# First attention of a fused eight-core kernel: the last 16 keys' softmax through PSUM, one head earlier

## The chip, the cores and the metric

One Trainium2 chip; the program runs on its 8 cores, each with its own share of the batch. The metric is device time in microseconds of the slowest core. An engine is one of PE (TensorE), DVE (VectorE), ACT (ScalarE), POOL (GpSimd); SP (SyncE) here only issues DMAs.

## What is computed

Two blocks, each a cross-attention and a feed-forward part, over x of 16 x 112 x 512 and a context of 16 x 375 x 256. The change lies in the first cross-attention. It attends to the first 359 context rows and, apart from them, to the last 16 ("dca"), and adds the two results:

```python
y_dca = y[:, -DCA:, :]
y_main = y[:, :-DCA, :]
...
def _attn(q, k, v):
    s = jnp.einsum('bhqd,bhkd->bhqk', q, k) * SCALE
    p = jax.nn.softmax(s, axis=-1)
    return jnp.einsum('bhqk,bhkd->bhqd', p, v)
...
ctx = _attn(qT, k.transpose(0, 2, 1, 3), v.transpose(0, 2, 1, 3))
...
ctx_dca = _attn(qT, k_dca.transpose(0, 2, 1, 3), v_dca.transpose(0, 2, 1, 3))
...
ctx = ctx + DCA_WEIGHT * ctx_dca
return ctx @ Wo + bo
```

There are 16 heads of 32 channels; `DCA_WEIGHT` is 1. Then follow the selection, the second attention and the expert feed-forward, in phases of their own.

## The kernel before

Each core has two batch elements (b = 0, 1), so 32 heads n = 16 b + h, in 8 groups of 4. `phase_attention0` (L151 on) is written out by hand as one instruction stream for each engine; waits on semaphores are the only order between engines, and on one engine everything runs in the order of the text. PE, ACT and DVE each run a loop over b and h, and helpers are put at fixed heads. In turn h:

- PE: `score(n+2)` (L791), the scores of two heads ahead; `pt(n-1)` (L812), three transposes of the probabilities of the head behind; behind the second head of a group `pv` (L797, L831), the values' product of the group before.
- ACT: `exp(n+1)` (L411) and `pt_out(n-1)` (L419), which copies the transposes out.
- DVE: `max_(n+1)` (L545), at the first head of a group `group_sums` (L550), at the third `o_out` (L557, L567), which divides a group's output by its sums. For group 6 (the last but one) `o_out` also adds the share of the last 16 keys (L565).

The last 16 keys of both batch elements and all heads are one small softmax over [112 rows, 32 heads x 16 keys], threaded through the heads of b = 1. All of it in turn: PE scores into the PSUM bank `tbank` (L923, h = 5); DVE `last_shift` (L611, L612, h = 6) subtracts each head's maximum, into `dexp` in SBUF; ACT exponentials of `dexp` in place (L473, h = 7); DVE `last_sums` (L618, L619, h = 9) sums and inverts; DVE `last_probs` (L625, h = 10) multiplies `dexp` in place; PE transposes into `tbank` (L929, h = 11); ACT copies to `pdT` (L476, h = 11); PE `mixes` (L936, h = 12), the values' product, into `tbank` for b = 0 and `wbank` for b = 1; DVE `last_out` (h = 13) adds the bias of the values (`v_cols`) into `oD` (L631, twice) and then adds `oD` to the outputs `oT` that the groups left (L636, twice: all four groups of b = 0, two of b = 1). `D_...` are counts of the semaphores of this side work; `D_OUT` is reached with the first L631.

PE's `out(g, b)` (L844) multiplies `oT` with the output weights: four for b = 0 at h = 14 and 15, four for b = 1 behind the last head. After it, `x_out` adds to x, and all engines meet at a barrier before the next phase.

In a row of the trace a tile has its memory's name: `dexp`, `pdT` and `oD` lie in `a_wq`, `oT` and the keys of the last 16 in `a_wd`; `a_tbank`, `a_w` (wbank), `a_s`, `a_proj`, `a_pt` and `a_o` are PSUM banks. Meanwhile POOL splits the second attention's weights into a high and a low part (L364, L366), all in SBUF.

Of the kernel before, what the change touches and what calls it, by code (L numbers as in the profile page):

```python
# [18 lines left out]
P = 128  # L19
# [133 lines left out]
def phase_attention0(nc, A, pre, ident, neg_half, x_all):  # L153
# [6 lines left out]
    with ExitStack() as ctx:  # L160
# [209 lines left out]
        def _(act):  # L370
# [75 lines left out]
            for b in range(B):  # L446
                for h in range(H):
                    n = b * H + h
                    ahead = b + 1 < B
                    if n < HEADS - 1:  # L450
                        exp(n + 1)
                    if n >= 1:
                        pt_out(n - 1)
                    if ahead:
                        if h in (1, 3, 4, 8):
                            square((1, 3, 4, 8).index(h), b + 1)
                        if h == 5:
                            take_tokens(b + 1)
                        if h in (6, 8, 9):
                            take_values((6, 8, 9).index(h), b + 1)  # L460
                        if h == 5:
                            act.wait_ge(d_by_dve, D_CENTRED)
                            act.activation(sq_d[:, :], raw_d[:, :], ACT.Square, scale=HD0 ** -0.5).then_inc(d_by_act, 1)
                        if h >= 12:
                            chunk(h - 12, b + 1)
                    else:
                        if h == 3:
                            act.wait_ge(d_by_pe, D_KEYS_T)
                            act.activation(kdT[:, :, :], wbank[:, 0:NG * DR].rearrange("p (g s) -> p g s", s=ND), ACT.Identity,
                                           bias=db, scale=dw).then_inc(d_by_act, 1)  # L470
                        if h == 7:
                            act.wait_ge(d_by_dve, D_SHIFTED)
                            act.activation(dexp[:, :], dexp[:, :], ACT.Exp).then_inc(d_by_act, 1)  # L473
                        if h == 11:
                            act.wait_ge(d_by_pe, D_PROBS_T)
                            act.activation(pdT[:, :, :], tbank[:, 0:NG * S].rearrange("p (g s) -> p g s", g=NG), ACT.Copy).then_inc(d_by_act, 1)  # L476
            pt_out(HEADS - 1)
# [2 lines left out]
        def _(dve):  # L480
# [71 lines left out]
            def o_out(i):  # L552
# [9 lines left out]
                if i == GROUPS - 2:  # L562
                    dve.tensor_tensor(o_part[:, :], obank[:, 0:S], rT[:, :], ALU.mult).then_inc(o_done, 1)
                    dve.wait_ge(o_done, i + 1)
                    dve.tensor_tensor(oT[:, b, g, :], o_part[:, :], oD[:, b, g, :], ALU.add).then_inc(oT_ready, 1)  # L565
                    return
                dve.tensor_tensor(oT[:, b, g, :], obank[:, 0:S], rT[:, :], ALU.mult).then_inc(o_done, 1)  # L567
# [47 lines left out]
            def last_sums():  # L615

                dve.wait_ge(d_by_act, D_EXPS)
                link(dve.tensor_reduce(dsum[:, :], dexp[:, :].rearrange("p (h k) -> p h k", k=ND), AXX, ALU.add))  # L618
                link.mark(dve.reciprocal(dsum[:, :], dsum[:, :]))  # L619

            def last_probs():

                link.wait()
                heads = dexp[:, :].rearrange("p (h k) -> p h k", k=ND)
                dve.tensor_tensor(heads, heads, dsum[:, :].unsqueeze(2).broadcast_to(d_heads), ALU.mult).then_inc(d_by_dve, 1)  # L625

            def last_out():

                for b in range(B):
                    dve.wait_ge(d_by_pe, D_MIXES + b)  # L630
                    dve.tensor_tensor(oD[:, b, :, :], (wbank if b else tbank)[:, 0:NG * S].rearrange("p (g s) -> p g s", g=NG),  # L631
                                      v_cols[:, :].unsqueeze(2).broadcast_to([P, NG, S]), ALU.add).then_inc(d_by_dve, 1)
                for b, groups in enumerate((NG, NG // 2)):
                    dve.wait_ge(d_by_dve, D_OUT + b)
                    dve.wait_ge(o_done, b * NG + groups)
                    dve.tensor_tensor(oT[:, b, 0:groups, :], oT[:, b, 0:groups, :], oD[:, b, 0:groups, :], ALU.add).then_inc(oT_ready, 1)  # L636

            dve.memset(rows_wide[0:ROW, :], 0.0).then_inc(rows_loaded, 1)
            centre_key_bias()
# [28 lines left out]
            for b in range(B):  # L668
                for h in range(H):
# [29 lines left out]
                    else:  # L699
                        if h == 4:  # L700
                            last_keys_own()
                        if h == 6:
                            last_shift()
                        if h == 9:
                            last_sums()
                        if h == 10:
                            last_probs()
                        if h == 13:
                            last_out()
            group_sums(GROUPS - 1)  # L710
            x_out(0)
            o_out(GROUPS - 1)
# [4 lines left out]
        def _(pe):  # L717
# [117 lines left out]
            def out(g, b):  # L835
# [3 lines left out]
                else:  # L839
                    pe.wait_ge(oT_ready, max(2, 1 + g) if b else 1)  # L840
                if g == 0:
                    pe.wait_ge(d_by_dve, D_OUT + 1)
                    pe.wait_ge(w_o, 32)
                ins = pe.matmul((tbank if b else wbank)[0:S, :], oT[:, b, g, :], wo[:, g, :], start=g == 0, stop=g == NG - 1)  # L844
                if g == NG - 1:
                    ins.then_inc(wos, 1)
# [33 lines left out]
            for b in range(B):  # L880
                for h in range(H):
# [29 lines left out]
                    else:  # L911
# [6 lines left out]
                        if h == 5:  # L918
# [4 lines left out]
                                    ins = pe.matmul(tbank[0:S, place:place + G * ND], q_all[:, k, g, :],  # L923
                                                    kd_own[:, g * B + k, :, :].rearrange("p j k -> p (j k)"), start=True, stop=True)
                            ins.then_inc(d_by_pe, 1)
                        if h == 11:
                            pe.wait_ge(d_by_dve, D_PROBS)
                            for g in range(NG):
                                ins = pe.transpose(tbank[:, g * S:(g + 1) * S], dexp[:, g * P:(g + 1) * P], ident[0:S, 0:S])  # L929
                            ins.then_inc(d_by_pe, 1)  # L930
                        if h == 12:
                            pe.wait_ge(d_by_act, D_PROBS_OUT)
                            for k in range(B):
                                half = slice(k * G * ND, (k + 1) * G * ND)
# [1360 lines left out]
```

## Time and profile before

| | us |
|---|---|
| median of 3 runs | 371.3 (370.85 to 372.35) |
| profiled execution | 371.04 |
| its span on the slowest core (core 6) | 369.3 |
| span of all cores | 367.0 to 369.3 |
| PE busy in the span | 351.5 (95%) |
| DVE, ACT, POOL busy | 237.9, 195.9, 135.5 |

All rows below are of core 6. Times are from the start of its span; the first attention ends at about 106 us. A timeline's row gives start, length and, in brackets, how long the engine was idle before it and whose work ended that. Rows of one engine can overlap by about a tenth of a microsecond, since an instruction begins while the one before it drains; ends of matmuls are modelled. "x3" means three instructions in one row (a matmul of fp32 appears as more than one).

### The profile page before, as it was taken

To read this page: it belongs to the slowest core of one execution; us is meant where nothing else is said; L and a number is where in the kernel's file an instruction comes from. 1 tells how busy PE (TensorE), PEld (TensorE's weight loads), DVE (VectorE), ACT (ScalarE), POOL (GpSimd) and SP (SyncE) were. 2 spreads that over 40 slices of the span, in tenths; PEclk is the share of its full clock that TensorE was granted. 3 is DMA by queue.
4 is the path that set the end of the run, shared out by engine and by line. 5 is a ranking of instruction groups with operands and counts; after the bars stand their busy time and mean duration, and the time that the engine had idled before them with its cause. 6 is when DMAs were issued, how large, how long until landed. Compare 5 with 4: busy or idle time off the path is not lost. (4 is left out here: it accounts for less than half of the span.)

```text
span 369.3 us, 6296 instructions; the slowest of 8 cores (367.0 to 369.3 us)
## 1 busy us (share of the span) xinstructions
PE 351.5 (95%) x2233; PEld 277.4 (75%) x2233; DVE 237.9 (64%) x525; ACT 195.9 (53%) x639; POOL 135.5 (37%) x170
## 2 busy tenths in 40 slices
PE   8999999998999988989999999999899999999996
PEld 3635556676577767878888878888778889999974
DVE  5565656467547876659776696659567266997600
ACT  2255446866236757658666665558346253675300
POOL 2034485999125463314455473313102022500000
PEclk9999999999999999999999999999999999999999
DMA  7999930000000008200920030100339836000000
GB/s 171 316 238 293 212 60 2 3 0 2 2 1 3 0 2 240 101 2 9 249 87 2 0 114 2 58 0 8 108 99 299 273 97 211 2 0 3 2 24 25
DMA packets 16773, 30.62 MB, mean 83 GB/s; under 512 B 4531, under 2 KB 5171, under 8 KB 16742
## 3 DMA queue, kind: packets, MB, share of 16 engines
q1 hardware_dynamic: 16308, 30.04, 28.6%
q8 instruction: 18, 0.29, 0.3%
q10 hardware_dynamic: 434, 0.18, 0.3%
q14 instruction: 13, 0.11, 0.1%
HBM read 29.75 MB, written 0.46 MB: 82 GB/s over the span
## 5 line engine op out<-in xcount | busy, mean ns | idle before, releaser
L1149 POOL TENSOR_TENSOR a_msq<-a_msq,a_eps 125x4 f32<-125x4 f32 (+1 forms) x32 | 12.0, 376 | 80.5 <-ACT a_squares L1190 80.5
L1151 POOL TENSOR_TENSOR a_root<-a_msq,neg_half 125x4 f32<-125x4 f32 (+1 forms) x32 | 34.7, 1084 | 2.5
L1190 ACT ACTIVATE a_squares<-a_proj 125x128 bf16<-125x128 f32 (+1 forms) x112 | 29.5, 288 | 9.1 <-PE a_proj L1572 9.1
L1389 DVE TENSOR_TENSOR a_probsT_lo<-a_pt,a_probsT_hi 125x336 fp32r<-125x336 f32 x30 | 15.0, 500 | 18.8 <-ACT a_probsT_hi L1221 18.7
L1221 ACT ACTIVATE a_probsT_hi<-a_pt 125x336 fp32r<-125x336 f32 x30 | 14.1, 470 | 23.1 <-PE a_m L1572 20.3
L1358 DVE TENSOR_TENSOR a_kn<-a_proj,a_root 125x512 f32<-125x512 f32 (+1 forms) x28 | 19.3, 688 | 8.7 <-POOL a_root L1151 8.4
L1190 ACT ACTIVATION_READ_ACCUMULATOR a_squares<-a_proj 125x1 f32 (+1 forms) x112 | 24.4, 220 | 0.0
L1212 ACT ACTIVATE a_probs<-a_s,a_nmax 112x375 f32<-112x375 f32 x30 | 17.7, 589 | 5.6 <-DVE a_nmax L1377 5.6
L1205 ACT ACTIVATE a_keysT_hi<-a_t 128x500 fp32r<-128x500 f32 x21 | 12.9, 614 | 12.3 <-PE a_t L1602 12.3
L1602 PE MATMUL a_t<-ident,a_kn 125*128 125x125 f32 (+1 forms) x116 | 17.2, 270 | 2.3 <-DVE a_keysT_lo L1371 2.1
L1572 PE MATMUL a_proj<-pre_kq_wk_hi,a_ctxT_hi 128*125 128x512 f32 x44 | 19.4, 441 | 0.0
L1626 PE MATMUL a_pt<-ident,a_probs 112*125 112x112 f32 x90 | 15.5, 282 | 2.2 <-DVE a_probsT_lo L1389 2.2
L1602 PEld LDWEIGHTS a_t<-ident,a_kn 125*128 125x128 f32 (+1 forms) x116 | 13.0, 140 | 5.9 <-DVE a_kn L1358 3.3
L1377 DVE TENSOR_REDUCE a_nmax<-a_s 112x1 f32<-112x375 f32 x30 | 16.2, 541 | 1.9 <-PE a_s L1572 1.9
L1572 PE MATMUL a_proj<-pre_kq_wk_hi,pre_kq_ctxT_lo 128*125 128x512 f32 x44 | 17.3, 394 | 0.0
L1572 PE MATMUL a_proj<-pre_kq_wk_lo,a_ctxT_hi 128*125 128x512 f32 x44 | 17.3, 394 | 0.0
L812 PEld LDWEIGHTS a_pt<-ident,a_probs 112*125 112x125 f32 x72 | 11.1, 188 | 8.3 <-ACT a_probs L411 3.3
L411 ACT ACTIVATE a_probs<-a_s,a_nmax 112x359 f32<-112x359 f32 x20 | 11.3, 566 | 9.4 <-DVE a_nmax L545 9.4
L791 PE MATMUL a_s<-a_keysT,a_qT 128*112 128x359 f32 x40 | 15.7, 479 | 0.0
L318 POOL TENSOR_TENSOR a_rstd<-a_msq,neg_half 125x16 f32<-125x16 f32 (+1 forms) x4 | 11.6, 2900 | 11.2 <-DVE a_msq L515 11.2
L1572 PE MATMUL a_m<-a_probsT_hi,a_ctx_tok_hi 125*128 125x448 f32 x42 | 15.4, 367 | 0.0
L1371 DVE TENSOR_TENSOR a_keysT_lo<-a_t,a_keysT_hi 128x500 fp32r<-128x500 f32 x21 | 14.1, 669 | 2.0 <-ACT a_keysT_hi L1205 2.0
(492 smaller groups left out, 1143.8 us busy)
## 6 DMA issues: line engine op xcount, KB each, us to landing
pre_wq_loaded<-in_L_xattn_Wq SPq DMA_DIRECT2D x4, 1024.0 KB, 11.7
a_wo_loaded<-in_L_xattn_Wo SPq DMA_DIRECT2D x4, 1024.0 KB, 8.5
pre_late_w_gate_loaded<-in_L_ffn_W_gate SPq DMA_DIRECT2D x1, 2752.0 KB, 15.1
pre_late_w_up_loaded<-in_L_ffn_W_up SPq DMA_DIRECT2D x1, 2752.0 KB, 21.6
f_w_down_loaded<-in_L_ffn_W_down SPq DMA_DIRECT2D x1, 2560.0 KB, 11.5
pre_wk_loaded<-in_L_xattn_Wk SPq DMA_DIRECT2D x4, 512.0 KB, 9.3
a_wv<-in_L_xattn_Wv SPq DMA_DIRECT2D x4, 512.0 KB, 4.1
a_wq<-in_L_xattn_Wq SPq DMA_DIRECT2D x1, 1024.0 KB, 9.9
```

The source lines that it names most:

```text
L791: pe.matmul(scores_bank(n)[0:S, 0:NM], qT[:, h, :], keysT[:, h // G, :], start=True, stop=True).then_inc(scores, 1)
L1151: pool.tensor_tensor(root[0:rows, m % 4, :], msq[0:rows, m % 4, :], neg_half[0:rows, :].broadcast_to([rows, G]), ALU.pow).then_inc(roots, 1)
L1190: ins = act.activation(squares[0:rows, m % 4, cols], unit_bank(m)[0:rows, cols], ACT.Square, scale=SCALE, accum_out=msq[0:rows, m % 4, j:j ...
L1212: act.activation(probs[:, n % 4, :], score_bank(n)[0:S, 0:KV], ACT.Exp, bias=nmax[:, n % 4:n % 4 + 1], accum_out=sums[:, n % 4:n % 4 + 1]) ...
L1221: act.activation(probsT[0][:, :, n % G, :].bitcast(FP32R), pt_bank(n)[0:KR, 0:KT * S].rearrange("p (t s) -> p t s", t=KT), ACT.Copy).then_ ...
L1358: dve.tensor_tensor(kn[0:rows, m % 2, :].rearrange("p (h d) -> p h d", h=G), unit_bank(m)[0:rows, :].rearrange("p (h d) -> p h d", h=G), r ...
L1371: dve.tensor_tensor(keysT[1][:, i % 2, :, cols].bitcast(FP32R), unit_tbank(m)[:, 0:G * KR].rearrange("p (h s) -> p h s", h=G), keysT[0][:, ...
L1377: dve.tensor_reduce(nmax[:, n % 4:n % 4 + 1], score_bank(n)[0:S, 0:KV], AXX, ALU.max, negate=True).then_inc(maxes, 1)
L1389: dve.tensor_tensor(probsT[1][:, :, n % G, :].bitcast(FP32R), pt_bank(n)[0:KR, 0:KT * S].rearrange("p (t s) -> p t s", t=KT), probsT[0][:, ...
L1572: ins = pe.matmul(out, a, b, start=k == 0, stop=k == len(parts) - 1)
L1602: ins = pe.transpose(unit_tbank(m)[:, j * rows:(j + 1) * rows], kn[0:rows, m % 2, j * P:(j + 1) * P], ident[0:rows, 0:rows])
L1626: ins = pe.transpose(pt_bank(n)[0:KR, t * S:(t + 1) * S], probs[:, n % 4, t * KR:(t + 1) * KR], ident[0:S, 0:S])
```

## The change

Five edits, all in the last 16 keys' part.

- ACT writes the exponentials to `tbank`, in PSUM, instead of `dexp` in place.
- DVE sums them there (`last_sums`, now at h = 8), and `last_probs` (now h = 9) reads them there and writes `dexp`.
- PE's transposes are at h = 10 and its mixes at h = 11, ACT's copy at h = 10.
- `last_out` is one call for each b, at h = 12 and 13. It adds mix, bias and `oT` in one SCALAR_TENSOR_TENSOR for each group, straight from PSUM; only for groups 2 and 3 of b = 1 it still writes `oD`.
- The waits on `D_OUT` are adapted: reached once, by that last write.

```diff
--- before.py
+++ after.py
@@ -470,8 +470,8 @@
                                            bias=db, scale=dw).then_inc(d_by_act, 1)
                         if h == 7:
                             act.wait_ge(d_by_dve, D_SHIFTED)
-                            act.activation(dexp[:, :], dexp[:, :], ACT.Exp).then_inc(d_by_act, 1)
-                        if h == 11:
+                            act.activation(tbank[0:S, :], dexp[:, :], ACT.Exp).then_inc(d_by_act, 1)
+                        if h == 10:
                             act.wait_ge(d_by_pe, D_PROBS_T)
                             act.activation(pdT[:, :, :], tbank[:, 0:NG * S].rearrange("p (g s) -> p g s", g=NG), ACT.Copy).then_inc(d_by_act, 1)
             pt_out(HEADS - 1)
@@ -562,6 +562,7 @@
                 if i == GROUPS - 2:
                     dve.tensor_tensor(o_part[:, :], obank[:, 0:S], rT[:, :], ALU.mult).then_inc(o_done, 1)
                     dve.wait_ge(o_done, i + 1)
+                    dve.wait_ge(d_by_dve, D_OUT)
                     dve.tensor_tensor(oT[:, b, g, :], o_part[:, :], oD[:, b, g, :], ALU.add).then_inc(oT_ready, 1)
                     return
                 dve.tensor_tensor(oT[:, b, g, :], obank[:, 0:S], rT[:, :], ALU.mult).then_inc(o_done, 1)
@@ -615,25 +616,28 @@
             def last_sums():
 
                 dve.wait_ge(d_by_act, D_EXPS)
-                link(dve.tensor_reduce(dsum[:, :], dexp[:, :].rearrange("p (h k) -> p h k", k=ND), AXX, ALU.add))
+                link(dve.tensor_reduce(dsum[:, :], tbank[0:S, :].rearrange("p (h k) -> p h k", k=ND), AXX, ALU.add))
                 link.mark(dve.reciprocal(dsum[:, :], dsum[:, :]))
 
             def last_probs():
 
                 link.wait()
-                heads = dexp[:, :].rearrange("p (h k) -> p h k", k=ND)
-                dve.tensor_tensor(heads, heads, dsum[:, :].unsqueeze(2).broadcast_to(d_heads), ALU.mult).then_inc(d_by_dve, 1)
-
-            def last_out():
-
-                for b in range(B):
-                    dve.wait_ge(d_by_pe, D_MIXES + b)
-                    dve.tensor_tensor(oD[:, b, :, :], (wbank if b else tbank)[:, 0:NG * S].rearrange("p (g s) -> p g s", g=NG),
-                                      v_cols[:, :].unsqueeze(2).broadcast_to([P, NG, S]), ALU.add).then_inc(d_by_dve, 1)
-                for b, groups in enumerate((NG, NG // 2)):
-                    dve.wait_ge(d_by_dve, D_OUT + b)
-                    dve.wait_ge(o_done, b * NG + groups)
-                    dve.tensor_tensor(oT[:, b, 0:groups, :], oT[:, b, 0:groups, :], oD[:, b, 0:groups, :], ALU.add).then_inc(oT_ready, 1)
+                dve.tensor_tensor(dexp[:, :].rearrange("p (h k) -> p h k", k=ND), tbank[0:S, :].rearrange("p (h k) -> p h k", k=ND),
+                                  dsum[:, :].unsqueeze(2).broadcast_to(d_heads), ALU.mult).then_inc(d_by_dve, 1)
+
+            def last_out(b):
+
+                dve.wait_ge(d_by_pe, D_MIXES + b)
+                bank_ = wbank if b else tbank
+                groups = NG // 2 if b else NG
+                dve.wait_ge(o_done, b * NG + groups)
+                for g in range(groups):
+                    ins = dve.scalar_tensor_tensor(out=oT[:, b, g, :], in0=bank_[:, g * S:(g + 1) * S], scalar=v_cols[:, g:g + 1], in1=oT[:, b, g, :],
+                                                   op0=ALU.add, op1=ALU.add)
+                ins.then_inc(oT_ready, 1)
+                if b:
+                    dve.tensor_tensor(oD[:, b, groups:NG, :], bank_[:, groups * S:NG * S].rearrange("p (g s) -> p g s", g=NG - groups),
+                                      v_cols[:, groups:NG].unsqueeze(2).broadcast_to([P, NG - groups, S]), ALU.add).then_inc(d_by_dve, 1)
 
             dve.memset(rows_wide[0:ROW, :], 0.0).then_inc(rows_loaded, 1)
             centre_key_bias()
@@ -701,12 +705,12 @@
                             last_keys_own()
                         if h == 6:
                             last_shift()
+                        if h == 8:
+                            last_sums()
                         if h == 9:
-                            last_sums()
-                        if h == 10:
                             last_probs()
-                        if h == 13:
-                            last_out()
+                        if h in (12, 13):
+                            last_out(h - 12)
             group_sums(GROUPS - 1)
             x_out(0)
             o_out(GROUPS - 1)
@@ -839,8 +843,8 @@
                 else:
                     pe.wait_ge(oT_ready, max(2, 1 + g) if b else 1)
                 if g == 0:
-                    pe.wait_ge(d_by_dve, D_OUT + 1)
                     pe.wait_ge(w_o, 32)
+                    pe.wait_ge(d_by_dve, D_OUT)
                 ins = pe.matmul((tbank if b else wbank)[0:S, :], oT[:, b, g, :], wo[:, g, :], start=g == 0, stop=g == NG - 1)
                 if g == NG - 1:
                     ins.then_inc(wos, 1)
@@ -923,12 +927,12 @@
                                     ins = pe.matmul(tbank[0:S, place:place + G * ND], q_all[:, k, g, :],
                                                     kd_own[:, g * B + k, :, :].rearrange("p j k -> p (j k)"), start=True, stop=True)
                             ins.then_inc(d_by_pe, 1)
-                        if h == 11:
+                        if h == 10:
                             pe.wait_ge(d_by_dve, D_PROBS)
                             for g in range(NG):
                                 ins = pe.transpose(tbank[:, g * S:(g + 1) * S], dexp[:, g * P:(g + 1) * P], ident[0:S, 0:S])
                             ins.then_inc(d_by_pe, 1)
-                        if h == 12:
+                        if h == 11:
                             pe.wait_ge(d_by_act, D_PROBS_OUT)
                             for k in range(B):
                                 half = slice(k * G * ND, (k + 1) * G * ND)
```

On DVE, from the pair behind `last_shift` on: `a0_s0`, `a0_s1` and `a0_proj0` are the banks of the heads' scores, each row with `a0_nmax` is a head's maximum. Before:

```order
L545 TENSOR_REDUCE a0_nmax<-a0_s1 112x1 [waits a0_scores]
L550 RECIPROCAL a0_rsum<-a0_sums 112x4 [waits a0_exps]
L545 TENSOR_REDUCE a0_nmax<-a0_proj0 112x1 [waits a0_scores]
L618 TENSOR_REDUCE a0_dsum<-a0_wq 112x32 [waits a0_d_by_act]
L619 RECIPROCAL a0_dsum<-a0_dsum 112x32 [waits a0_vlink]
L545 TENSOR_REDUCE a0_nmax<-a0_s0 112x1 [waits a0_scores]
L557 COPY a0_rT<-a0_o 128x112 [waits a0_pvs]
L567 TENSOR_TENSOR a0_wd<-a0_o,a0_rT 128x112 [waits a0_vlink]
L625 TENSOR_TENSOR a0_wq<-a0_wq,a0_dsum 112x512 [waits a0_vlink]
```

And now:

```order
L545 TENSOR_REDUCE a0_nmax<-a0_s1 112x1 [waits a0_scores]
L550 RECIPROCAL a0_rsum<-a0_sums 112x4 [waits a0_exps]
L619 TENSOR_REDUCE a0_dsum<-a0_tbank 112x32 [waits a0_d_by_act]
L620 RECIPROCAL a0_dsum<-a0_dsum 112x32 [waits a0_vlink]
L545 TENSOR_REDUCE a0_nmax<-a0_proj0 112x1 [waits a0_scores]
L625 TENSOR_TENSOR a0_wq<-a0_tbank,a0_dsum 112x512 [waits a0_vlink]
L545 TENSOR_REDUCE a0_nmax<-a0_s0 112x1 [waits a0_scores]
L557 COPY a0_rT<-a0_o 128x112 [waits a0_pvs]
L568 TENSOR_TENSOR a0_wd<-a0_o,a0_rT 128x112 [waits a0_vlink]
```

The sums moved ahead of one maximum (head 26), and the division ahead of another (head 27) and of a group's output.

On PE, behind the transposes of head 25 (the first row). Before:

```order
L812 MATMUL a0_proj1<-ident,a0_probs 125x112 x2
L791 MATMUL a0_proj0<-a0_keysT,a0_qT 112x359 [waits a0_exps]
L812 MATMUL a0_pt<-ident,a0_probs 125x112 [waits a0_pt_done,a0_proj1_out,a0_exps]
L812 MATMUL a0_pt<-ident,a0_probs 125x112 x2
L929 MATMUL a0_tbank<-ident,a0_wq 128x112 [waits a0_d_by_dve]
L929 MATMUL a0_tbank<-ident,a0_wq 128x112 x3
L791 MATMUL a0_s0<-a0_keysT,a0_qT 112x359 [waits a0_exps]
L812 MATMUL a0_proj1<-ident,a0_probs 125x112 [waits a0_pt_done,a0_proj1_out,a0_exps]
L812 MATMUL a0_proj1<-ident,a0_probs 125x112 x2
L936 MATMUL a0_tbank<-a0_wq,a0_vd_own 128x112 [waits a0_d_by_act]
```

And now:

```order
L816 MATMUL a0_proj1<-ident,a0_probs 125x112 x2
L933 MATMUL a0_tbank<-ident,a0_wq 128x112 [waits a0_d_by_dve]
L933 MATMUL a0_tbank<-ident,a0_wq 128x112 x3
L795 MATMUL a0_proj0<-a0_keysT,a0_qT 112x359 [waits a0_exps]
L816 MATMUL a0_pt<-ident,a0_probs 125x112 [waits a0_pt_done,a0_proj1_out,a0_exps]
L816 MATMUL a0_pt<-ident,a0_probs 125x112 x2
L940 MATMUL a0_tbank<-a0_wq,a0_vd_own 128x112 [waits a0_d_by_act]
```

Transposes and mixes each stand one score and one head's transposes earlier. On ACT, L476 moved likewise ahead of one `exp` and one `pt_out`. At the outputs DVE had L631, L631, L636, L636 in a row behind the maximum of head 30:

```order
L545 TENSOR_REDUCE a0_nmax<-a0_s0 112x1 [waits a0_scores]
L631 TENSOR_TENSOR a0_wq<-a0_tbank,a0_v_cols 128x448 [waits a0_d_by_pe]
L631 TENSOR_TENSOR a0_wq<-a0_w,a0_v_cols 128x448 [waits a0_d_by_pe]
L636 TENSOR_TENSOR a0_wd<-a0_wd,a0_wq 128x448 [waits a0_o_done,a0_d_by_dve]
L636 TENSOR_TENSOR a0_wd<-a0_wd,a0_wq 128x224 [waits a0_o_done,a0_d_by_dve]
```

It now has four additions ahead of that maximum and three instructions behind it:

```order
L635 SCALAR_TENSOR_TENSOR a0_wd<-a0_tbank,a0_v_cols,a0_wd 128x112 [waits a0_o_done,a0_d_by_pe]
L635 SCALAR_TENSOR_TENSOR a0_wd<-a0_tbank,a0_v_cols,a0_wd 128x112 x3
L545 TENSOR_REDUCE a0_nmax<-a0_s0 112x1 [waits a0_scores]
L635 SCALAR_TENSOR_TENSOR a0_wd<-a0_w,a0_v_cols,a0_wd 128x112 [waits a0_o_done,a0_d_by_pe]
L635 SCALAR_TENSOR_TENSOR a0_wd<-a0_w,a0_v_cols,a0_wd 128x112
L639 TENSOR_TENSOR a0_wq<-a0_w,a0_v_cols 128x224
```

Each of the new additions reads a PSUM bank, `oT` in SBUF and one number per partition of `v_cols` in SBUF; each L636 read two SBUF tiles.

## Rows read from the trace of the kernel before

**Rows 1.** Busy time by stretch: length, then each engine (x instructions), PEclk, DMA, GB/s.

```profile
82.50:94.48 11.98, 10.21 (x117) 7.73 (x115) 9.26 (x16) 7.15 (x23) 11.28 (x5) 1.00 0.00 1
94.48:104.80 10.32, 10.32 (x61) 5.11 (x62) 2.74 (x9) 1.89 (x5) 0.00 (x0) 1.00 0.01 2
```

**Rows 2.** Timeline of PE: start us, us, engine, line, instruction, [idle before <-releaser].

```profile
86.14 0.48 PE L812 MATMUL a_proj<-ident,a_probs 112*125 112x112 f32 x3
86.45 0.77 PE L791 MATMUL a_proj<-a_keysT,a_qT 128*112 128x359 f32 x2
87.06 0.48 PE L812 MATMUL a_pt<-ident,a_probs 112*125 112x112 f32 x3
87.64 0.60 PE L929 MATMUL a_tbank<-ident,a_wq 112*128 112x112 f32 x4
88.08 0.77 PE L791 MATMUL a_s<-a_keysT,a_qT 128*112 128x359 f32 x2
88.69 0.48 PE L812 MATMUL a_proj<-ident,a_probs 112*125 112x112 f32 x3
89.54 0.81 PE L936 MATMUL a_tbank<-a_wq,a_vd_own 64*128 64x112 f32 x5 [0.37 <-ACT a_wq L476]
...
91.15 0.86 PE L791 MATMUL a_s<-a_keysT,a_qT 128*112 128x359 f32 x2
...
93.16 0.58 PE L812 MATMUL a_proj<-ident,a_probs 112*125 112x112 f32 x3
94.48 1.97 PE L844 MATMUL a_w<-a_wo,a_wd 128*112 128x512 f32 x4 [0.74 <-DVE a_wd L636]
```

**Rows 3.** Timeline of PE's weight loads (PEld), at the same three places.

```profile
87.64 0.39 PEld L929 LDWEIGHTS a_tbank<-ident,a_wq 112*128 112x128 f32 x4 [0.28 <-DVE a_wq L625]
...
89.53 0.63 PEld L936 LDWEIGHTS a_tbank<-a_wq,a_vd_own 64*128 64x128 f32 x5 [0.55 <-ACT a_wq L476]
...
94.48 0.27 PEld L844 LDWEIGHTS a_w<-a_wo,a_wd 128*112 128x112 f32 x2 [0.92 <-DVE a_wd L636]
```

**Rows 4.** Timeline of DVE from 80 us.

```profile
80.93 0.69 DVE L612 TENSOR_TENSOR a_wq<-a_tbank,a_dmax 112x512 f32<-112x512 f32 x1
...
83.64 0.69 DVE L618 TENSOR_REDUCE a_dsum<-a_wq 112x32 f32<-112x512 f32 x1 [0.41 <-ACT a_wq L473]
...
84.62 0.47 DVE L545 TENSOR_REDUCE a_nmax<-a_s 112x1 f32<-112x359 f32 x1
...
85.89 0.28 DVE L567 TENSOR_TENSOR a_wd<-a_o,a_rT 128x112 f32<-128x112 f32 x1
86.08 1.50 DVE L625 TENSOR_TENSOR a_wq<-a_wq,a_dsum 112x512 f32<-112x512 f32 x1
...
90.72 0.62 DVE L631 TENSOR_TENSOR a_wq<-a_tbank,a_v_cols 128x448 f32<-128x448 f32 x1 [1.30 <-PE a_tbank L936]
...
91.80 2.93 DVE L636 TENSOR_TENSOR a_wd<-a_wd,a_wq 128x448 f32<-128x448 f32 x2
...
95.69 0.27 DVE L565 TENSOR_TENSOR a_wd<-a_wq 128x112 f32<-128x112 f32 x1
```

**Rows 5.** Timeline of ACT over the same heads.

```profile
84.36 0.58 ACT L411 ACTIVATE a_probs<-a_proj,a_nmax 112x359 f32<-112x359 f32 x1
...
86.66 0.45 ACT L419 ACTIVATE a_probsT<-a_proj 125x336 f32<-125x336 f32 x1 [0.75 <-PE a_proj L812]
...
88.94 0.54 ACT L476 ACTIVATE a_wq<-a_tbank 128x448 f32<-128x448 f32 x1
```

**Rows 6.** Timeline of POOL over the same heads.

```profile
84.67 2.36 POOL L366 TENSOR_TENSOR pre_kq_wk_lo<-pre_wk_loaded,pre_kq_wk_hi 128x1024 fp32r<-128x1024 f32 x1
...
89.41 4.53 POOL L366 TENSOR_TENSOR pre_kq_wq_lo<-pre_wq_loaded,pre_kq_wq_hi 128x2048 fp32r<-128x2048 f32 x1
```

**Rows 7.** Timeline of all engines in the second attention, at 182 us.

```profile
182.59 0.93 POOL L1172 TENSOR_TENSOR pre_b_gate_lo<-pre_b_gate_loaded,pre_b_gate_hi 72x344 fp32r<-72x344 f32 x1
182.73 0.68 DVE L1367 SCALAR_TENSOR_TENSOR a_qT_lo<-a_t,a_g_col,a_qT_hi 128x448 fp32r<-128x448 f32 x1
```

## The prediction

> **What bounds the kernel now.** I read the busy times by stretch first, then the timelines of the engines over the last heads of the first attention. From 94.48 us to the end of that attention PE has no idle moment: 10.32 of 10.32 us [rows 1], behind the first output product. In the 12 us before, it is busy 10.21 of 11.98 us. The granted clock is 1.00 in both stretches, and DMA does next to nothing. So whatever moves the first output product (L844, 94.48) earlier moves the end of this attention by as much.
>
> PE stands still ahead of three instructions, all of the last 16 keys' softmax: the transposes L929, the mixes L936, the first output product L844. Each follows a transpose L812 of the ordinary heads. Where nothing holds it, the next instruction starts 0.31 us behind such a transpose (86.14 to 86.45); here it is 0.58, 0.85 and 1.32 us [rows 2]. The last includes 0.10 us by which that L812 row is itself longer (0.58 against 0.48). Above free flow: 0.27 + 0.54 + 0.91 = 1.72 us. The weight loads say the same: 0.28 + 0.55 + 0.92 = 1.75 us [rows 3]. PE's own brackets give only 0.37 + 0.74 = 1.11 us [rows 2], as ends of matmuls are modelled and the pipe still drains. I use the distances between starts.
>
> Who is late? L929 waits for L625 on DVE, L844 for L636 on DVE. These two took 1.50 and (both parts) 2.93 us [rows 4], and both read two SBUF tiles. L612, of L625's shape but with one input in PSUM, took 0.69. POOL's L366, with two SBUF inputs, ran from 84.67 to 87.03 and from 89.41 to 93.94 [rows 6]. L625 ended at 87.58, L636 at 94.73: each shortly behind POOL. L567, PSUM and SBUF, ran in full inside POOL's first stretch in 0.28 us [rows 4]. So a DVE instruction with two SBUF inputs stood still until POOL was done; one with a PSUM input did not. L936 is late by queue order: ACT reads the transposes out (L476, 88.94) one head after they could be there [rows 5].
>
> **The change part by part.** Heads are counted in the second batch; max(n), exp(n), score(n) are those of global head n.
>
> *Exponentials to PSUM (L473).* One ACT instruction, same length taken. Only DVE waits for it, so 0 us on PE.
>
> *Sums one head up.* L618 still waits for the same end of L473 and starts at 83.64; but max(26) was ahead of it and is now behind, so it starts at 84.62 [rows 4]. exp(26), which began at 84.36 [rows 5], begins near 85.15. Queued behind max(26) on DVE are the division and max(27); behind exp(26) on ACT, pt_out(24) and exp(27). PE first needs exp(26) for the score at 86.89 (below): cover of about a microsecond.
>
> *Division from PSUM, one head up.* L625 starts 0.44 behind max(26), near 85.06, takes the 0.69 of L612 and ends near 85.75, instead of 87.58. PE reaches the transposes at 86.45, 0.7 us later: the wait of 0.27 is gone. The bounds of its price are 0.69 (L612) and 1.50 (L625 itself); I take 0.69 because its inputs are of L612's kind.
>
> *Read-out L476 one head up.* max(27) now starts at 85.67 and ends near 86.14; exp(27) runs to about 86.75 (0.58), pt_out(25) 0.45, then L476 0.54: end near 87.74 if nothing on ACT overlaps, 87.63 with the tenth by which its rows do overlap. On PE: transposes 86.45, score 0.44 behind (87.64 to 88.08), transpose 0.61 behind, mixes 0.31 behind, 87.81 [rows 2]. Slack 0.1 us: the tightest place of the change. The wait of 0.54 is gone, with 0 to 0.1 coming back.
>
> *Outputs by group.* From 87.81 the mixes take PE 1.61 us (89.54 to 91.15). DVE could use tbank 1.18 us behind their start (90.72), so at 88.99. Four SCALAR_TENSOR_TENSOR at 0.28 (L567's size) end at 90.1. The nearest row of that kind, 448 wide, takes 0.68 [rows 7], so 0.28 to 0.33 each. PE goes on: score(30) 89.42, transpose 90.03, score(31) 90.34, transpose 90.95; then as before 1.40 to the transpose that stood at 93.16, now 92.35, and 0.41 to L844: 92.76. DVE: max(30) after score(30), from 90.3, then two more of them and one addition of 224 columns (under L631's 0.62): done near 91.9, cover 0.8 us. Instead of 94.73, so the wait of 0.91 is gone. That PE waits for D_OUT instead of D_OUT + 1 is only a new count.
>
> *o_out(6) and its addition L566* now fall near 93.1, inside POOL's second stretch, with two SBUF inputs. It will be held to 93.94 and end near 94.2. Behind it on DVE is only the last reciprocal, which PE needs behind the last head's transpose, near 97: cover of over 2.5 us, 0 us.
>
> What is late next? PE's pass over its own queue. The only other wait left in the stretch, for probsT ahead of the sixth group's product, lies before all this. POOL ends at 93.94, DMA is idle, and both attentions meet at a barrier, so the later phases start earlier by the full gain.
>
> **One rule weighed.** L1367 is of the new form: PSUM, a scalar per partition in SBUF, an SBUF tile. It ran from 182.73 inside POOL's L1172 (two SBUF inputs, 182.59 to 183.52) and took 0.68 us, where 448 elements from PSUM in L631 took 0.62: not held [rows 7, 4]. The Trainium skill ("SBUF — State Buffer", "SBUF: two separate sides") says that VectorE and GpSimd take turns on a shared port pair as an exclusive lock when VectorE's instruction has two SBUF inputs. L625 and L636 here agree. If the scalar counted as one of those inputs, the new additions would be held, with the time of the second rival below; by the row, they run freely.
>
> **The sum.** PE's first output product goes from 94.48 to 92.76: 1.72 us; bounds 1.1 us (PE's brackets) and 1.82 us (with the tenth of the longer row). The profiled execution took 371.04 us, of them 369.3 span: 369.3 after the change. The three runs have their median at 371.3: 369.6.
>
> **Rivals.**
> 1. *The division is still held.* For: it runs in the same stretch of POOL, and its dsum and output are in SBUF. Against: L567 and L612. Then it ends near 87.5, max(27), exp(27), pt_out(25) and L476 follow (0.53 + 0.58 + 0.45 + 0.54), and the mixes start at 89.6 instead of 87.81: 1.8 us lost, nothing left. 371.3.
> 2. *The new additions are held (slower).* POOL's second L366 starts at 89.41, after two of the four. The third then waits to 93.94; third and fourth, max(30), two more and the 224 columns (4 x 0.28, some 0.5, 0.62) bring D_OUT to near 96.2, against 94.48 for PE's product now: +1.7, so 373.0. It decides once one of them has not begun by 89.41. Against: [rows 7].
> 3. *Half of it.* The slack of 0.1 us at L476 is gone through a longer write or read of PSUM by some tenths (nothing here shows exponentials written to PSUM), or later phases give something back. Gain 0.5 to 1.1: 370.2 to 370.8.
> 4. *More than the sum*, over 1.9 us, as other waits shrink too: 369.2.
>
> **How the numbers follow.** Forecast as summed 0.66, rivals 1 to 4: 0.07, 0.05, 0.14, 0.08. The runs before lie 0.45 below and 1.05 above their median, and about 0.5% (1.86 us) is what a measurement here can tell from no change; the border is 369.44, only 0.15 below my value. So of the 0.66 some 0.26 falls under it; with rival 4 and a little scatter from 3 faster gets 0.36, slower only the outer part of rival 2 (0.04), same 0.60. The range: 368.9 (gain of 1.9 and half a microsecond of scatter) to 371.4 (rival 1), leaving out rival 2 and the outer scatter.
>
> **What the profile will show.** If right: L625 at 0.69 us; no bracket ahead of the transposes and at most 0.1 ahead of the mixes; the six additions at about 0.3 each inside POOL's L366; L566 held to POOL's end; PE's first output product near 92.8 and the next attention's first DVE row 1.7 earlier. The division at 1.5, or one addition of microseconds, shows rival 1 or 2; a bracket "<-ACT L476" over 0.1 shows rival 3. It would be wrong, too, if the later phases do not shift as a block.

## The result, and the profile after

| | before | changed |
|---|---|---|
| median, us | 371.46 | 369.68 |
| profiled execution, us | 371.04 | 370.13 |
| its span on the slowest core, us | 369.3 | 368.4 |
| ratio to before | | 0.9951 (95%: 0.9938 to 0.9963) |

Medians are of seven runs each; one run of before and two of the changed kernel took 388 us (in these two, some cores were granted a clock of 0.92), and the ratio is of the others alone. The gain is 0.49%, 1.8 us, against a forecast of 369.6 and 1.7.

The two spans differ by only 0.9 us, since this execution of the changed kernel (core 2) was 0.88 us behind already before the first edited instruction: PE's scores of the last keys start at 79.26, before at 78.38, and the sixth group's product at 85.42, before at 84.54. So I compare distances. The yardstick **D** is the time from that product (L797; L801 in the changed file, which is 4 lines longer from there) to PE's first output product (L844; L848). Before it was 94.48 - 84.54 = 9.94 us. The timeline of PE in the changed kernel, columns as in [rows 2]:

```profile
85.42 0.40 PE L801 MATMUL a_o<-ident,a_rsum 112*32 112x112 f32 x8 [0.56 <-ACT a_probsT L419]
...
87.02 0.48 PE L816 MATMUL a_proj<-ident,a_probs 112*125 112x112 f32 x3
87.33 0.55 PE L933 MATMUL a_tbank<-ident,a_wq 112*128 112x112 f32 x4
...
88.33 0.48 PE L816 MATMUL a_pt<-ident,a_probs 112*125 112x112 f32 x3
88.73 0.81 PE L940 MATMUL a_tbank<-a_wq,a_vd_own 64*128 64x112 f32 x5
...
93.28 0.58 PE L816 MATMUL a_proj<-ident,a_probs 112*125 112x112 f32 x3
93.69 1.88 PE L848 MATMUL a_w<-a_wo,a_wd 128*112 128x512 f32 x4
```

D = 93.69 - 85.42 = 8.27 us. It does not hang on the core: D is 9.93 to 9.95 us on all eight cores of before and 8.27 or 8.28 on all eight of the changed kernel. There is no bracket ahead of the transposes L933, the mixes L940 or the output product; in [rows 2] two of the three have one. The distances behind the head's transposes are 0.31, 0.40 and 0.41 us, where [rows 2] had 0.58, 0.85 and 1.32. The one bracket that stays is ahead of the sixth group.

The timeline of DVE, against [rows 4]:

```profile
85.87 0.68 DVE L625 TENSOR_TENSOR a_wq<-a_tbank,a_dsum 112x512 f32<-112x512 f32 x1
...
89.91 1.06 DVE L635 SCALAR_TENSOR_TENSOR a_wd<-a_tbank,a_v_cols,a_wd 128x112 f32<-128x112 f32 x4 [0.77 <-PE a_tbank L940]
...
91.69 0.57 DVE L635 SCALAR_TENSOR_TENSOR a_wd<-a_w,a_v_cols,a_wd 128x112 f32<-128x112 f32 x2
...
94.03 0.46 DVE L566 TENSOR_TENSOR a_wd<-a_wq 128x112 f32<-128x112 f32 x1
...
105.49 0.69 DVE L104 BATCH_NORM_STATS2 f_stats<-x_all 112x6 f32<-112x512 f32 x1 [0.69 <-PEq L160]
```

The division (L625) takes 0.68 us instead of 1.50. The six additions (L635) take 1.06 us for four and 0.57 for two. L566, the one addition left with two SBUF tiles, takes 0.46 instead of 0.27. The last row opens the next phase: 105.49, before 106.36. With the late start taken out that is 1.75 us. From there to the end of the span it is 262.9 us in both kernels (368.4 - 105.49 and 369.3 - 106.36): nothing was given back. ACT and POOL, against [rows 5] and [rows 6]:

```profile
83.86 0.60 ACT L473 ACTIVATE a_tbank<-a_wq 112x512 f32<-112x512 f32 x1
...
87.92 0.54 ACT L476 ACTIVATE a_wq<-a_tbank 128x448 f32<-128x448 f32 x1
```

```profile
85.55 2.36 POOL L366 TENSOR_TENSOR pre_kq_wk_lo<-pre_wk_loaded,pre_kq_wk_hi 128x1024 fp32r<-128x1024 f32 x1
87.86 1.89 POOL L364 CAST pre_kq_wq_hi<-pre_wq_loaded 128x2048 fp32r<-128x2048 f32 x1
89.82 4.53 POOL L366 TENSOR_TENSOR pre_kq_wq_lo<-pre_wq_loaded,pre_kq_wq_hi 128x2048 fp32r<-128x2048 f32 x1
```

The four additions at 89.91 lie wholly inside POOL's subtraction (89.82 to 94.35). Its L364 took 1.89 us here; below I come back to that.

### The profile page after: what moved, and what is told of

It reads as the page before. It is cut to its first block and busy times, and to the rows that moved or that the text cites. A ratio compares the mean times of both kernels' runs of the same rounds, so it can differ in the third digit from the quotient of the medians.

```text
span 368.4 us, 6300 instructions; the slowest of 8 cores (365.6 to 368.4 us)
## 1 busy us (share of the span) xinstructions
PE 351.8 (95%) x2233; PEld 277.8 (75%) x2233; DVE 235.1 (64%) x528; ACT 196.0 (53%) x639; POOL 135.0 (37%) x170
## 5 line engine op out<-in xcount | busy, mean ns | idle before, releaser
L1576 PE MATMUL a_m<-a_probsT_lo,a_ctx_tok_hi 125*128 125x448 f32 x42 | 15.2, 363 | 0.0
```

Of the source, the lines that this page charges most:

```text
L1576: ins = pe.matmul(out, a, b, start=k == 0, stop=k == len(parts) - 1)
```

## The experiments

Theory A: a DVE instruction with two SBUF inputs stands still while POOL subtracts, and the change gains by taking these inputs from PSUM. Theory B: the gain comes from less work and an earlier place in the order. The edits are shown against the changed kernel or against before, as said. Each "ratio" is to runs of before on the same chip.

### Exponentials in SBUF again (sbuf_exps)

```diff
--- the changed kernel
-                            act.activation(tbank[0:S, :], dexp[:, :], ACT.Exp).then_inc(d_by_act, 1)
+                            act.activation(dexp[:, :], dexp[:, :], ACT.Exp).then_inc(d_by_act, 1)
...
-                link(dve.tensor_reduce(dsum[:, :], tbank[0:S, :].rearrange("p (h k) -> p h k", k=ND), AXX, ALU.add))
+                link(dve.tensor_reduce(dsum[:, :], dexp[:, :].rearrange("p (h k) -> p h k", k=ND), AXX, ALU.add))
...
-                dve.tensor_tensor(dexp[:, :].rearrange("p (h k) -> p h k", k=ND), tbank[0:S, :].rearrange("p (h k) -> p h k", k=ND),
-                                  dsum[:, :].unsqueeze(2).broadcast_to(d_heads), ALU.mult).then_inc(d_by_dve, 1)
+                heads = dexp[:, :].rearrange("p (h k) -> p h k", k=ND)
+                dve.tensor_tensor(heads, heads, dsum[:, :].unsqueeze(2).broadcast_to(d_heads), ALU.mult).then_inc(d_by_dve, 1)
```

> The changed kernel with its exponentials in SBUF as before (L473, sums and division there), orders and additions as changed. Yardstick D: from PE's start of the sixth group's product to its first output product; 9.94 us before, 8.27 changed. Theory A (two SBUF inputs on DVE stand still until POOL's running subtraction ends): the division takes some 2.4 us instead of 0.68, since it now begins right behind POOL's start; max, exponential, read-out and mixes follow, D 9.8 to 9.9, time 371.3, the whole gain gone although only one of two held instructions is back. Theory B (what counted was the place in the order, and less work): division 0.69 to 0.8, D 8.3 to 8.4, 369.7.

Ratio 0.9996 (0.9979 to 1.0013): no gain left. Timelines of DVE, POOL and PE of this kernel:

```profile
84.61 2.55 DVE L626 TENSOR_TENSOR a_wq<-a_wq,a_dsum 112x512 f32<-112x512 f32 x1
```

```profile
84.26 2.35 POOL L366 TENSOR_TENSOR pre_kq_wk_lo<-pre_wk_loaded,pre_kq_wk_hi 128x1024 fp32r<-128x1024 f32 x1
```

```profile
84.13 0.40 PE L801 MATMUL a_o<-ident,a_rsum 112*32 112x112 f32 x8 [0.56 <-ACT a_probsT L419]
...
87.22 0.60 PE L933 MATMUL a_tbank<-ident,a_wq 112*128 112x112 f32 x4 [1.00 <-DVE a_wq L626]
...
89.11 0.81 PE L940 MATMUL a_tbank<-a_wq,a_vd_own 64*128 64x112 f32 x5 [0.37 <-ACT a_wq L476]
...
94.07 1.88 PE L848 MATMUL a_w<-a_wo,a_wd 128*112 128x512 f32 x4
```

The division now takes 2.55 us and ends 0.55 us behind POOL's subtraction (86.61). PE waits 1.00 us for it and then 0.37 for the read-out. D = 94.07 - 84.13 = 9.94 us, to the hundredth that of before, although the additions at the end are free. This is the prediction's first rival made real. Theory B's 8.3 is out.

One core of the same execution shows the stall by its size. On seven cores POOL's subtraction starts 0.13 us behind PE's sixth group's product, and D is 9.94 or 9.95 us. On core 1 it starts 0.77 us ahead of it (83.99 against 84.76). The division begins there at the same distance behind that product as elsewhere (0.47 us), but is held for 1.67 us instead of 2.55, and D is 9.05 us. With the same program in the same order, the place of POOL's subtraction alone moved PE's output product by 0.9 us.

### The old additions again (old_adds)

```diff
--- the changed kernel
-            def last_out(b):
+            def last_out():
...
+                for b in range(B):
+                    dve.wait_ge(d_by_pe, D_MIXES + b)
+                    dve.tensor_tensor(oD[:, b, :, :], (wbank if b else tbank)[:, 0:NG * S].rearrange("p (g s) -> p g s", g=NG),
+                                      v_cols[:, :].unsqueeze(2).broadcast_to([P, NG, S]), ALU.add).then_inc(d_by_dve, 1)
+                for b, groups in enumerate((NG, NG // 2)):
...
+                    dve.tensor_tensor(oT[:, b, 0:groups, :], oT[:, b, 0:groups, :], oD[:, b, 0:groups, :], ALU.add).then_inc(oT_ready, 1)
```

> The changed kernel with the outputs added as before: oD for both batch elements in SBUF, then oT + oD from SBUF, at head 13; exponentials in PSUM and all moves stay. Theory A: the first addition is held to the end of POOL's last subtraction. That now ends 0.47 us earlier against the yardstick than before (8.93 against 9.40), as POOL itself is no longer held by the division. So D 9.4 to 9.5, 371.0: of 1.67 us only 0.45 left. Theory B: 0.69 + 0.38 us for the additions, D at most 8.5, 369.9.

Ratio 0.9986 (0.9967 to 1.0004). Timelines of DVE, POOL and PE:

```profile
84.83 0.68 DVE L624 TENSOR_TENSOR a_wq<-a_tbank,a_dsum 112x512 f32<-112x512 f32 x1
...
91.71 2.38 DVE L636 TENSOR_TENSOR a_wd<-a_wd,a_wq 128x448 f32<-128x448 f32 x2
```

```profile
86.81 1.89 POOL L364 CAST pre_kq_wq_hi<-pre_wq_loaded 128x2048 fp32r<-128x2048 f32 x1
88.79 4.52 POOL L366 TENSOR_TENSOR pre_kq_wq_lo<-pre_wq_loaded,pre_kq_wq_hi 128x2048 fp32r<-128x2048 f32 x1
```

```profile
84.38 0.40 PE L797 MATMUL a_o<-ident,a_rsum 112*32 112x112 f32 x8 [0.56 <-ACT a_probsT L419]
...
93.84 1.97 PE L844 MATMUL a_w<-a_wo,a_wd 128*112 128x512 f32 x4 [1.02 <-DVE a_wd L636]
```

The division is short and yet D is 93.84 - 84.38 = 9.46 us: only 0.48 of 1.67 us is left, and PE's bracket ahead of the output product has grown from 0.74 to 1.02 us. It came there earlier, and the additions end with POOL all the same. The forecast for D, 9.4 to 9.5, held, and so did its reason: the 0.48 us is POOL's doing, whose L364 takes 1.89 us, so that its last subtraction ends earlier.

### No moves (old_heads)

```diff
--- the changed kernel
-                        if h == 10:
+                        if h == 11:
                             act.wait_ge(d_by_pe, D_PROBS_T)
...
-                        if h == 8:
+                        if h == 9:
                             last_sums()
-                        if h == 9:
+                        if h == 10:
                             last_probs()
-                        if h in (12, 13):
-                            last_out(h - 12)
+                        if h == 13:
+                            last_out(0)
+                            last_out(1)
...
-                        if h == 10:
+                        if h == 11:
                             pe.wait_ge(d_by_dve, D_PROBS)
...
-                        if h == 11:
+                        if h == 12:
                             pe.wait_ge(d_by_act, D_PROBS_OUT)
```

> The changed kernel's PSUM forms at the old heads (sums h = 9, division h = 10, transposes and read-out h = 11, mixes h = 12, additions h = 13): none of the moves. Theory A: the division ends 0.7 us earlier than before; max(28), its exponential and read-out follow, so PE's wait ahead of the mixes, 0.54 before, goes too without any move: D 8.3 to 8.4, 369.7. Rival C (the prediction's reading that this wait is one of order on ACT): 0.4 to 0.5 us stay ahead of the mixes, D 8.7 to 8.8, 370.2.

Ratio 0.9953 (0.9935 to 0.9971). Timelines of PE, DVE and ACT:

```profile
85.48 0.40 PE L802 MATMUL a_o<-ident,a_rsum 112*32 112x112 f32 x8 [0.57 <-ACT a_probsT L419]
...
89.72 0.81 PE L941 MATMUL a_tbank<-a_wq,a_vd_own 64*128 64x112 f32 x5
...
93.76 1.88 PE L849 MATMUL a_w<-a_wo,a_wd 128*112 128x512 f32 x4
```

```profile
87.03 0.68 DVE L625 TENSOR_TENSOR a_wq<-a_tbank,a_dsum 112x512 f32<-112x512 f32 x1
87.62 0.52 DVE L545 TENSOR_REDUCE a_nmax<-a_s 112x1 f32<-112x359 f32 x1
```

```profile
89.06 0.55 ACT L476 ACTIVATE a_wq<-a_tbank 128x448 f32<-128x448 f32 x1
```

D = 93.76 - 85.48 = 8.28 us: the whole gain without any move. The read-out L476 ends at 89.61, 0.1 us ahead of the mixes. With a division of 0.68 us the next maximum starts 0.83 us sooner after the sixth group's product (87.62 - 85.48 = 2.14 us, against 87.51 - 84.54 = 2.97 before), and exponential and read-out follow. Rival C's 8.7 is out.

### The moves alone (moves_only)

```diff
--- before
-                        if h == 11:
+                        if h == 10:
                             act.wait_ge(d_by_pe, D_PROBS_T)
...
-                        if h == 9:
+                        if h == 8:
                             last_sums()
-                        if h == 10:
+                        if h == 9:
                             last_probs()
...
-                        if h == 11:
+                        if h == 10:
                             pe.wait_ge(d_by_dve, D_PROBS)
...
-                        if h == 12:
+                        if h == 11:
                             pe.wait_ge(d_by_act, D_PROBS_OUT)
```

> The kernel before with the moves alone: exponentials in SBUF, additions at head 13 as before, but sums, division, transposes, read-out and mixes each one head earlier. Theory A: both the division and the additions are held to the ends of POOL's two subtractions, the first of them longer than before since it begins earlier: division 2.4 to 2.6 us, D 9.9 to 10.0, 371.3 to 371.5: nothing. Theory B (the moves carry part of the gain): D 9.0 to 9.5, 370.5.

Ratio 0.9997 (0.9979 to 1.0015). The timeline of DVE, and D from PE's:

```profile
85.78 2.56 DVE L625 TENSOR_TENSOR a_wq<-a_wq,a_dsum 112x512 f32<-112x512 f32 x1
...
94.31 1.17 DVE L636 TENSOR_TENSOR a_wd<-a_wd,a_wq 128x448 f32<-128x448 f32 x2
```

```profile
85.30 0.40 PE L797 MATMUL a_o<-ident,a_rsum 112*32 112x112 f32 x8 [0.57 <-ACT a_probsT L419]
...
95.26 1.09 PE L844 MATMUL a_w<-a_wo,a_wd 128*112 128x512 f32 x2
```

D = 9.96 us. The division, begun earlier, only stands longer (2.56 us). The forecast had the additions held too, and here it missed in part: they come so late that POOL's subtraction (90.17 to 94.70) holds them for a quarter of a microsecond only, 1.17 us against 0.92 unheld in the next run, and PE does not wait for them. The division alone sets D. On cores 5 and 7 POOL's subtraction again starts 0.8 us ahead of the sixth group's product, the division takes 1.66 and 1.67 us, and D is 9.05; on the other six it is 9.94 to 9.96.

### POOL later, all else as before (pool_later)

```diff
--- before
                 pool.wait_ge(kq_hi, n + 1)
+                if n == 2:
+                    pool.wait_ge(d_by_dve, D_PROBS)
+                if n == 3:
+                    pool.wait_ge(oT_ready, 2)
```

> The kernel before, unchanged but for POOL: its third subtraction waits for the division on DVE, its fourth for the additions into oT. All work is still done; POOL ends some 3 us later, which nothing waits for. Theory A: division 0.69 instead of 1.50, additions 1.1 instead of 2.93 us, D 8.3 to 8.5, 369.7 to 369.9: as fast as the change. Theory B: durations as before or D over 9.5, 371.3.

Ratio 0.9957 (0.9940 to 0.9974). Timelines of DVE, POOL and PE (DVE's lines are 4 higher here: L629 is the division, L640 the additions, L569 group 6's addition):

```profile
87.22 0.68 DVE L629 TENSOR_TENSOR a_wq<-a_wq,a_dsum 112x512 f32<-112x512 f32 x1
...
92.17 0.92 DVE L640 TENSOR_TENSOR a_wd<-a_wd,a_wq 128x448 f32<-128x448 f32 x2
...
94.29 3.59 DVE L569 TENSOR_TENSOR a_wd<-a_wq 128x112 f32<-128x112 f32 x1
```

```profile
88.05 2.36 POOL L370 TENSOR_TENSOR pre_kq_wk_lo<-pre_wk_loaded,pre_kq_wk_hi 128x1024 fp32r<-128x1024 f32 x1 [2.31 <-DVE a_wq L629]
...
93.24 4.52 POOL L370 TENSOR_TENSOR pre_kq_wq_lo<-pre_wq_loaded,pre_kq_wq_hi 128x2048 fp32r<-128x2048 f32 x1 [0.99 <-DVE a_wd L640]
```

```profile
85.67 0.40 PE L801 MATMUL a_o<-ident,a_rsum 112*32 112x112 f32 x8 [0.57 <-ACT a_probsT L423]
...
93.95 1.88 PE L848 MATMUL a_w<-a_wo,a_wd 128*112 128x512 f32 x4
```

The instructions of before, every one with its SBUF inputs and at its old place, take 0.68 and 0.92 us once POOL does not subtract beside them, and D is 8.28 us, on all eight cores. This run alone separates the stall from the work: what the change removed in DVE's own time is worth nothing here. The stall has not gone, either: it sits on L569 now, 3.59 us, until POOL's subtraction ends at 97.76, where nobody on PE's path waits for it.

### One more edit: the exponentials ahead of head 24's (exp_first, exp_first_again)

```diff
--- the changed kernel
                     ahead = b + 1 < B
+                    if not ahead and h == 7:
+                        act.wait_ge(d_by_dve, D_SHIFTED)
+                        act.activation(tbank[0:S, :], dexp[:, :], ACT.Exp).then_inc(d_by_act, 1)
                     if n < HEADS - 1:
                         exp(n + 1)
...
-                        if h == 7:
-                            act.wait_ge(d_by_dve, D_SHIFTED)
-                            act.activation(tbank[0:S, :], dexp[:, :], ACT.Exp).then_inc(d_by_act, 1)
```

> The changed kernel with one more edit: on ACT the 512 exponentials of the last 16 keys (L473) stand ahead of head 24's exponential instead of behind head 22's read-out. ACT idled 0.48 us there; from D_SHIFTED on it could work. The read-out of head 23 should come 0.4 us earlier and take most of PE's 0.56 us ahead of the sixth group's product. Measured from PE's start of the last keys' scores to the first output product: 16.10 us before, 14.43 changed, expected here 14.0; 369.2 to 369.3. If instead the 0.56 us has another cause, or head 24's exponential (0.1 us later) sets it, 14.4 and 369.7.

> exp_first again, beside the changed kernel. Its trace had 0.44 us less up to the first output product (13.99 against 14.43), so 0.9940 of before is expected, 0.1% under the changed kernel. If the 0.44 us were given back behind the first attention, both ratios would be alike and the stretch from the last addition into x to the end of the span longer by 0.4 us.

> The changed kernel itself, timed beside exp_first_again on the same chip, so that the two ratios share the runs of before. Expected 0.9952 of before, D 8.27 us.

Timelines of ACT and PE of exp_first:

```profile
82.54 0.60 ACT L452 ACTIVATE a_tbank<-a_wq 112x512 f32<-112x512 f32 x1
83.08 0.54 ACT L411 ACTIVATE a_probs<-a_s,a_nmax 112x359 f32<-112x359 f32 x1
...
84.48 0.46 ACT L419 ACTIVATE a_probsT<-a_proj 125x336 f32<-125x336 f32 x1
```

```profile
79.27 1.78 PE L927 MATMUL a_tbank<-a_wd,a_q_all 128*112 128x64 f32 x16
...
84.99 0.40 PE L801 MATMUL a_o<-ident,a_rsum 112*32 112x112 f32 x8
...
93.26 1.88 PE L848 MATMUL a_w<-a_wo,a_wd 128*112 128x512 f32 x4
```

From the last keys' scores (79.27) to the output product it is 13.99 us, as forecast (changed: 14.43; before: 94.48 - 78.38 = 16.10). The bracket ahead of the sixth group is gone; 13.99 again in the second trace. The times: first 0.9947 (0.9926 to 0.9967), then, beside the changed kernel on one chip, 0.9931 (0.9913 to 0.9950) against 0.9950 (0.9936 to 0.9963). The order is the expected one; the intervals overlap, so the 0.1% rests on the traces, and that exp_first is faster than the change is not shown by the times. Behind the first attention the second trace has 263.0 us, nothing given back. In changed_again D is 8.27 to 8.28 us on cores 0, 1 and 7, as forecast.

### An output product moved ahead of the last group (exp_first_out)

```diff
--- exp_first
             out(0, B - 1)
-            pv(GROUPS - 1)
             out(1, B - 1)
+            pv(GROUPS - 1)
```

> exp_first with the second output product of b = 1 ahead of the last group's values' product instead of behind it, to cover the wait for the last head's read-out. From the first output product to DVE's last addition into x: 10.42 us changed, expected 10.2 to 10.3, since PE has 0.17 us to win there; 369.1. If the last group's division becomes late for the last product, 10.4 or more.

Ratio 0.9925 (0.9900 to 0.9951), but from the first output product (95.13) to the last addition into x (105.55) it is 10.42 us, unchanged:

```profile
99.62 1.97 PE L848 MATMUL a_tbank<-a_wo,a_wd 128*112 128x512 f32 x4
101.52 0.79 PE L835 MATMUL a_o<-a_probsT,a_vals 125*32 125x112 f32 x24
```

The two products and the change to the group's product still take 1.90 us (99.62 to 101.52), 0.18 more than the 1.72 us from the first output product to the transposes behind it (95.13 to 96.85). So it was no wait for the read-out that I meant to cover, though in the changed kernel the group's weight load had a bracket of 0.77 us with ACT's name. It has one of 0.77 us here too, now put down to "issue". The forecast of 0.1 to 0.2 us missed, and the lower ratio can't be put down to this edit: the stretch before is 13.99 us (81.14 to 95.13) as without it, and this one is unchanged.

## Why the prediction was right, and where it was not

- **What bounds the kernel.** Right: 10.32 us of PE without a gap behind the output product, moved as a block. Forecast for that product 92.76, plus the 0.88 us of late start 93.64; measured 93.69. Behind it another 0.1 us came, since the first product's row shrank from 1.97 to 1.88 us. Of the steps on the way, the 1.40 us to the last transpose is 1.32 in the trace, and the 0.61 behind score(30) came as 0.69; the two errors cancel.
- **The division.** 0.69 forecast from L612's row, 0.68 measured; the bound of 1.50 was too low for its bad case: begun earlier, it stood for 2.55 us (sbuf_exps).
- **The read-out: this step was wrong in its cause.** The prediction called L936 "late by queue order" and credited the move with 0.54 us. old_heads has no move and no wait; moves_only has the moves and no gain, but for the two cores where POOL ran ahead. The wait was the division's stall again, passed on by max(28) and its exponential. The sum did not suffer, because the total was the distance from free flow whatever the cause; that is luck as far as the mechanism goes. Of the 0.54 us 0.45 came: the mixes still start 0.40 us behind the transpose ahead of them, with no bracket, so 0.31, a score's distance, was not their free flow.
- **The additions.** Right in place and kind; 1.06 us for four inside POOL's subtraction, where 1.12 to 1.3 was taken. All four began behind POOL's start; the prediction had two begin ahead of it. The Trainium skill ("SBUF — State Buffer", "SBUF: two separate sides") has VectorE and a GpSimd instruction that reads SBUF exclude each other when VectorE's has two SBUF inputs. L625 and L636 agree (1.50 and 2.93 us, unheld 0.68 and 0.92 in pool_later); with a PSUM tile, an SBUF tile and a scalar per partition from SBUF there was no hold, so the scalar does not count here.
- **POOL's end** was taken as fixed at 93.94, and it was not. With the late start taken out POOL ended at 93.47, 0.47 us earlier, as its L364 took 1.89 instead of 2.35 us. PE did not wait for POOL here, so it cost the sum nothing.
- **L566** was held as forecast (0.46 us, ended 94.49, 0.14 behind POOL) and cost nothing; with POOL it ended 0.6 us earlier than the forecast 94.2.
- **The sum treated the two waits as adding up.** With both held instructions freed, 1.67 us is gained. With only the division freed it is 0.48 (old_adds): the additions wait for the end of POOL's last subtraction, however early PE comes. With only the additions freed and the moves made it is 0 on seven cores and 0.89 on the eighth (sbuf_exps). With the additions freed at the old places it would be some 0.9 us by an estimate that no run tests: the mixes of before start 5.00 us behind the yardstick's start, and from there old_heads takes 4.04 us to the output product. The first rival says "nothing left" for a held division; that freeing the division alone leaves out most of the gain, the prediction did not say.
- **Rivals.** The first is what sbuf_exps measured; the price of 1.8 us for it came out as 1.67. The second did not occur. The third asked for a wait at L476: it ended 0.27 us ahead of the mixes, more slack than the 0.1 forecast. The fourth asked for over 1.9 us, and 1.8 was measured. The measured 0.49% lies at the border between "same" and "faster", where 0.60 and 0.36 of the chance stood.

## What to carry to other kernels

When a wait follows an instruction that is longer than its twin elsewhere in the trace, look at what the neighbour engine runs at that moment before moving anything: here the stall was worth all of the 1.7 us and the order none. An instruction held by another engine's long one can be freed by its operands (one of them in PSUM) or by moving the other engine's work, and all that the same queue holds must be looked at together: with only the first freed, the last still ended with POOL, and 0.48 of the 1.67 us was gained. Compare executions by distances from a point that the edit does not touch; the starts here differed by 0.9 us, half of the effect.

## What the runs showed of the hardware that was not expected

- The hold works both ways. POOL's L364 (a conversion of 128 x 2048, one SBUF input) takes 1.89 us when no DVE instruction with two SBUF inputs runs at its beginning (changed, old_adds, old_heads, pool_later), and 2.35 us before and in moves_only and 2.36 in sbuf_exps, where the held division does its work just then:

```profile
86.55 2.36 POOL L364 CAST pre_kq_wq_hi<-pre_wq_loaded 128x2048 fp32r<-128x2048 f32 x1
```

- So shortening the division also ended POOL's work 0.47 us sooner, which is the 0.48 us that old_adds kept.
- An instruction of DVE with two SBUF inputs that POOL's subtraction holds ends 0.55 us behind it when it is 512 wide (L625, L626), 0.48 or 0.49 when it is 448 wide (the first L636), 0.12 or 0.14 when it is 112 wide (L569, L566). Each is 0.13 to 0.15 us less than such an instruction takes unheld (0.68, 0.62, 0.27 us): nearly all of its own work comes only then.
- ACT's exponentials of 112 x 512 took 0.60 us into PSUM and 0.63 into SBUF, in each of the traces read.
- An idle bracket on a weight load is not always time lost for PE: with another output product in front of the last group's product, its 0.77 us stayed and only changed its name, and the stretch stayed at 10.42 us.
